# Two heads per table product, and the sum between two layers from loaded rows, in pairs of groups

## The diff under test

Tables: `low` is built for 32 heads of each half at a time and copied by ScalarE into `low_two`, which holds for each head a block of 2 x 32 columns that is zero except where partitions and half agree. One product over all 128 partitions then gives 32 x 64 numbers, the results of two heads; there are 128 such products in place of 256 of half the partitions and half the columns. The low table is finished ahead of the high one, so that ScalarE can copy it meanwhile. The columns in `k_out` are reordered to suit.

Sum between the layers: the expert rows are loaded by plain transfers into `ys` on the sync queue. GpSimd adds `acc` to the scaled rows, VectorE adds the two loaded rows, one after the other. Normalisation factors are computed for two groups at a time, and the order of the halves of the work becomes first 0, 1, 2, second 0, first 3, second 1, 2, 3, by pairs.

```diff
-        low = tmp("low", [P, 2, HH, LO])
+        low = tmp("low", [P, 2, HC, LO])
+        low_two = tmp("low_two", [P, 2, HC, 2, LO])
         high = tmp("high", [P, 2, HH, LO])
-        half_way = tmp("half_way", [P, 8, HC, LO // 2])
+        half_way = tmp("half_way", [P, 4, HC, LO // 2])
...
+        ys = tmp("ys", [P, 4, 2, W])
...
-            all_chunks(sp, chunk_loads)
+            final_chunk, half = all_chunks(sp, chunk_loads)
+            sp.wait_ge(y_stored[1], half * 64)
+            sp.sem_inc(outputs_out, 1)
+            sp.wait_ge(y_stored[0], half * 64 + 64)
+            sp.sem_inc(outputs_out, 1)
+            for g in range(G):
+                if g >= 4:
+                    sp.wait_ge(x1_done, g - 3)
+                for k in range(2):
+                    rows = y_rows[k * B * L + g * W:k * B * L + (g + 1) * W]
+                    sp.dma_start(ys[:, g % 4, k], rows.rearrange("(p b) h -> p (b h)", b=B)).then_inc(y_in[g % 4], 16)
 
...
+            nc.gpsimd.memset(low_two[:], 0.0).then_inc(pool_step, 1)
...
-            def add_first(g):
-
-                pool.wait_ge(acc_ready, g + 1)
-                if g >= 4:
-                    pool.wait_ge(first_in[g % 4], 16 * (g // 4))
-                nc.gpsimd.dma_start(acc[:, g], y_rows[g * W:(g + 1) * W].rearrange("(p b) h -> p (b h)", b=B),
-                                    accum_op=ALU.add).then_inc(first_in[g % 4], 16)
-
-            def add_second(g):
-
-                pool.wait_ge(first_in[g % 4], 16 * (g // 4 + 1))
-                if g >= 4:
-                    pool.wait_ge(second_in[g % 4], 16 * (g // 4))
-                rows = y_rows[B * L + g * W:B * L + (g + 1) * W]
-                nc.gpsimd.dma_start(acc[:, g], rows.rearrange("(p b) h -> p (b h)", b=B),
-                                    accum_op=ALU.add).then_inc(second_in[g % 4], 16)
-
-            def scale_rows(g):
+            for g in range(G):
                 pool.wait_ge(norm1_done, g + 1)
                 nc.gpsimd.tensor_tensor(rows3(g), rows3(g), row(1), ALU.mult).then_inc(scaled_done, 1)
-
-            pool.wait_ge(y_stored[1], half * 64)
-            pool.sem_inc(pool_turn, 1)
-            pool.wait_ge(y_stored[0], half * 64 + 64)
-            pool.sem_inc(pool_turn, 1)
-            for i in range(G + 2):
-                if i < G:
-                    add_first(i)
-                if i >= 2:
-                    add_second(i - 2)
-                    scale_rows(i - 2)
+                pool.wait_ge(scaled_done, 2 * g + 1)
+                pool.wait_ge(acc_ready, g + 1)
+                nc.gpsimd.tensor_tensor(rows3(g), rows3(g), for_batch(acc[:, g]), ALU.add).then_inc(scaled_done, 1)
...
+            def place_low(d):
+
+                act_e.wait_ge(pool_step, 5)
+                act_e.wait_ge(tables_done, 2 * d + 1)
+                if d:
+                    act_e.wait_ge(k_mm_done, 4)
+                for half in range(2):
+                    states = slice(half * N, (half + 1) * N)
+                    last = copy(low_two[states, :, :, half], low[states])
+                last.then_inc(low_placed, 2)
+
             for n in range(6, 16):
                 if n in (8, 12):
                     w0_high(n // 4)
                 spectrum_copy(n)
-            for c in range(KC):
+            place_low(0)
+            for c in range(2):
                 k_copy(c)
-                if c < 2:
-                    for e in range(2 * c + 4, 2 * c + 6):
-                        w0_high(e)
+            for e in range(4, 6):
+                w0_high(e)
+            place_low(1)
+            for c in range(2, 4):
+                k_copy(c)
+            for e in range(6, 8):
+                w0_high(e)
...
+            def first_half(j):
+                root(0, j, root1_done, mid_stats)
+                for g in (2 * j, 2 * j + 1):
+                    normalised(rows3(g), for_batch(ps[:, g % 4]), 0, g, norm1_ready, norm1_done)
+
+            def second_half(j):
+                root(1, j, root2_done, mid_stats2)
+                for g in (2 * j, 2 * j + 1):
+                    normalised(for_batch(xn1[:, g % 2]), rows3(g), 1, g, norm2_ready, xn1_done)
 
             def high_part(g):
                 act_e.wait_ge(xt1_done, g + 1)
                 copy(xt1_hi[:, g], ps[:, 4 + g % 2]).then_inc(xt1_hi_done, 1)
 
-            for i in range(G + LEAD + 1):
-                j, l = i - LEAD, i - LEAD - 1
-                if i < G:
-                    root(0, i, root1_done, mid_stats)
-                if 0 <= j < G:
-                    root(1, j, root2_done, mid_stats2)
-                if l >= 0:
-                    high_part(l)
-                if i < G:
-                    normalised(rows3(i), for_batch(ps[:, i % 4]), 0, i, norm1_ready, norm1_done)
-                if 0 <= j < G:
-                    normalised(for_batch(xn1[:, j % 2]), rows3(j), 1, j, norm2_ready, xn1_done)
+            for j in range(3):
+                first_half(j)
+            second_half(0)
+            first_half(3)
+            for j in range(1, 5):
+                for g in (2 * j - 2, 2 * j - 1):
+                    high_part(g)
+                if j < 4:
+                    second_half(j)
...
+            def times_power(a, b_, x, y, i, hs, flip):
+
+                c, s = (base[:, v, i, hs].unsqueeze(2).broadcast_to(x[:, :, a].shape) for v in (5, 6))
+                t = lambda j: half_way[:, j, :, a]
+                step.mark(tt(t(0), x[:, :, a], c, mul))
+                step.mark(tt(t(2), x[:, :, a], s, mul))
+                v1 = step.mark(tt(t(1), y[:, :, a], s, mul))
+                v2 = step.mark(tt(t(3), y[:, :, a], c, mul))
+                need(v1)
+                step.mark(tt(x[:, :, b_], t(0), t(1), add if flip else sub))
+                need(v2)
+                if flip:
+                    return tt(y[:, :, b_], t(3), t(2), sub)
+                return tt(y[:, :, b_], t(2), t(3), add)
+
+                re, im, g0, g1 = low[:, 0], low[:, 1], high[:, 0, hs], high[:, 1, hs]
+                one, two = slice(0, 1), slice(1, 2)
+                if d:
+                    dve.wait_ge(low_placed, 2)
+                step.mark(nc.vector.memset(re[:, :, one], 1.0))
+                step.mark(nc.vector.memset(im[:, :, one], 0.0))
+                step.mark(nc.vector.tensor_copy(re[:, :, two], base[:, 5, 0, hs].unsqueeze(2)))
+                step.mark(nc.vector.tensor_copy(im[:, :, two], base[:, 6, 0, hs].unsqueeze(2)))
+                step.mark(nc.vector.tensor_copy(g0[:, :, one], CTR[:, hs].unsqueeze(2)))
+                v = step.mark(ts(g1[:, :, one], CTI[:, hs].unsqueeze(2), -1.0, None, mul))
+                for n in range(1, 5):
+                    need(v)
+                    last = times_power(slice(0, 1 << n), slice(1 << n, 2 << n), re, im, n, hs, False)
+                    if n < 4:
+                        v = step.mark(last)
+                    else:
+                        last.then_inc(tables_done, 1)
+                dve.wait_ge(tables_done, 2 * d + 1)
+                    last = times_power(slice(0, 1 << n), slice(1 << n, 2 << n), g0, g1, n + 5, hs, True)
+                    if n < 4:
+                        need(step.mark(last))
+                        last.then_inc(tables_done, 1)
...
             def layer0_sum(g):
-                dve.wait_ge(second_in[g % 4], 16 * (g // 4 + 1))
-                dve.wait_ge(scaled_done, g + 1)
-                tt(rows3(g), rows3(g), for_batch(acc[:, g]), add).then_inc(x1_done, 1)
+                dve.wait_ge(scaled_done, 2 * g + 2)
+                dve.wait_ge(y_in[g % 4], 32 * (g // 4 + 1))
+                tt(rows3(g), rows3(g), for_batch(ys[:, g % 4, 0]), add).then_inc(y_added, 1)
+                dve.wait_ge(y_added, g + 1)
+                tt(rows3(g), rows3(g), for_batch(ys[:, g % 4, 1]), add).then_inc(x1_done, 1)
                 dve.wait_ge(x1_done, g + 1)
                 moments(rows3(g), 1, g, mid_stats2)
...
-            for i in range(G + LEAD + 1):
-                j, l = i - LEAD, i - LEAD - 1
-                if i < G:
-                    residual(i)
-                if 0 <= j < G:
-                    layer0_sum(j)
-                if i < G:
-                    norm_factors(0, i, root1_done, norm1_ready)
-                if 0 <= j < G:
-                    norm_factors(1, j, root2_done, norm2_ready)
-                if l >= 0:
-                    low1(l)
+            def first_half(j):
+                for g in (2 * j, 2 * j + 1):
+                    residual(g)
+                norm_factors(0, j, root1_done, norm1_ready)
+
+            def second_half(j):
+                for g in (2 * j, 2 * j + 1):
+                    layer0_sum(g)
+                    if j:
+                        low1(g - 2)
+                norm_factors(1, j, root2_done, norm2_ready)
+
+            for j in range(3):
+                first_half(j)
+            second_half(0)
+            first_half(3)
```

(85 more changed lines are left out.)

## The program it belongs to

```python
def _s4d_kernel(log_A_real, A_imag, C_re, C_im, log_dt, length):
    ...
    V = jnp.exp(dtA[:, :, None] * l[None, None, :])
    K = 2.0 * jnp.real(jnp.einsum('hn,hnl->hl', Ct, V))     # 128 heads, 64 states, 1024 lags
    return K
...
x = L0_attn_x
xn = _layernorm(x, axis=-1)
x = x + _L0_attn_ref(xn, ...) + _L0_ffn_ref(xn, ...)
xn = _layernorm(x, axis=-1)
x = x + _L1_attn_ref(xn, ...) + _L1_ffn_ref(xn, ...)
return x
```

## Where the time went without the edit

| | before |
|---|---|
| time, median of 3 | 931.84 us (931.76 to 932.21) |
| time of the profiled execution | 932.22 us |
| span of its profile | 930.5 us |
| TensorE (PE) busy | 804.6 us, 86% |
| VectorE (DVE) busy | 631.0 us, 68% |
| ScalarE (ACT) busy | 577.5 us, 62% |
| GpSimd (POOL) busy | 234.7 us, 25% |
| mean granted TensorE clock | 0.908 of full speed |

### Profiler output for the unedited kernel

One profiled execution on the slowest core, in us unless ns is written; L12 is line 12 of the kernel. 1 busy time (PEld: TensorE's weight loads), 2 busy tenths in 40 slices (PEclk: granted clock), 3 DMA queues, 4 the chain that ended last, 5 costly groups with the idle time before them and its releaser, 6 DMA issues.

```text
span 930.5 us, 12854 instructions
## 1 busy us (share of the span) xinstructions
PE 804.6 (86%) x4080; PEld 632.0 (68%) x4080; DVE 631.0 (68%) x1367; ACT 577.5 (62%) x1043; POOL 234.7 (25%) x296
## 2 busy tenths in 40 slices
PE   7965416499879999287999999999999999999997
PEld 7524305366546654186899998888888888888885
DVE  7699600677773557874877775767776777777776
ACT  5741101244434544454665667999999999999985
POOL 0078760037676666519100000000000000000000
PEclk9975555799999999658999999999999999999999
DMA  8534732056655625624000001222112111221222
GB/s 262 198 133 141 218 123 58 24 180 183 183 178 166 195 81 87 110 56 125 1 7 1 1 1 46 49 51 48 46 49 51 47 47 49 50 45 49 47 78 65
DMA packets 79276, 82.03 MB, mean 88 GB/s; under 512 B 10944, under 2 KB 63552, under 8 KB 78976
## 3 DMA queue, kind: packets, MB, share of 16 engines
q1 hardware_dynamic: 68224, 67.52, 25.5%
q0 software_dynamic: 6784, 13.44, 5.8%
q10 hardware_dynamic: 4224, 0.52, 0.4%
HBM read 57.76 MB, written 23.70 MB: 88 GB/s over the span
## 4 chain that ended last, share of the span: by engine, by line
PE 56%; DVE 7%; ACT 3%; issue 2%; DMA 1%; POOL 0%; SPq 0%; ACTq 0%; DVEq 0%
PE ps L1563 17%; PE ps L1565 17%; PE ps L1564 17%; PE ps L1798 3%; PE ps L1673 2%; ACT xn L868 1%; DVE stats L1381 1%; DVE sm L1430 1%; DVE mid L956 1%; DMA wc<-w_split 1%; DVE mid L958 0%; DVE mid L960 0%; DVE xn L1401 0%; DVE pt_lo L1450 0%; PE ps L1824 0%
## 5 line engine op out<-in xcount | busy, mean ns | idle before, releaser
L1536 DVE TENSOR_TENSOR hid_lo<-hid,hid_hi 128x512 fp32r<-128x512 f32 x256 | 176.4, 691 | 86.6 <-ACT hid_hi L935 83.9
L934 ACT ACTIVATE hid<-ps,b_sb 128x512 f32<-128x512 f32 x256 | 178.2, 696 | 21.4 <-PE ps L1565 3.3
L935 ACT ACTIVATE hid_hi<-ps,b_sb 128x512 fp32r<-128x512 f32 x256 | 176.7, 690 | 0.0
L1563 PE MATMUL ps<-hid_hi,w_lo 128*128 128x512 f32 x256 | 100.0, 391 | 1.8 <-DVE hid_lo L1536 1.8
L648 POOL DMA_INDIRECT y_rows<-yo,row_of x76 | 82.1, 1080 | 72.0 <-issue 67.6
L1563 PE MATMUL ps<-xt_hi,w_lo 128*128 (+1 forms) x256 | 100.3, 392 | 0.0
L1565 PE MATMUL ps<-hid_hi,w_hi 128*128 128x512 f32 x256 | 99.7, 389 | 0.0
L1565 PE MATMUL ps<-xt_hi,w_hi 128*128 (+1 forms) x256 | 99.7, 389 | 0.0
L1564 PE MATMUL ps<-xt_lo,w_hi 128*128 (+1 forms) x256 | 99.6, 389 | 0.0
L1564 PE MATMUL ps<-hid_lo,w_hi 128*128 128x512 f32 x256 | 99.6, 389 | 0.0
L606 POOL DMA_INDIRECT x_slots<-xn,slot x64 | 69.5, 1085 | 63.4 <-DVE expert_of L1170 44.2
(11 more groups left out here) (320 smaller groups left out, 1798.9 us busy)
## 6 DMA issues: line engine op xcount, KB each, us to landing
gate_row<-gates_dram SPq DMA_DIRECT2D x64, 256.0 KB, 4.8
wc<-w_split SPq DMA_DIRECT2D x19, 682.0 KB
x_slots<-prod SPq DMA_DIRECT2D x11, 520.0 KB, 11.2
w_split<-wc SPq DMA_DIRECT2D x8, 682.0 KB
xc<-x_slots SPq DMA_DIRECT2D x19, 260.0 KB
acc<-y_rows POOLq DMA_DIRECT2D x16, 256.0 KB, 6.3
acc<-w SPq DMA_DIRECT2D x16, 256.0 KB, 2.8
wd<-w SPq DMA_DIRECT2D x19, 192.0 KB
```

Source lines behind the costliest of these rows:

```text
L934: nc.scalar.activation(hid1[:, u % 4], ps[:, u % 4], ACT.Gelu_apprx_tanh, bias=b1_sb[:, u:u + 1])
L935: nc.scalar.activation(hid1_hi[:, u % 4], ps[:, u % 4], ACT.Gelu_apprx_tanh, bias=b1_sb[:, u:u + 1]).then_inc(hid1_done, 1)
L1536: tt(hid1_lo[:, u % 4], hid1[:, u % 4], hid1_hi[:, u % 4].bitcast(F32), sub).then_inc(hid1_lo_done, 1)
L1563: mm(dst, a_lo, b_hi, start=first, stop=False)
```

## Measured

The kernel now needs 1.1% more time.

The change brought no gain: 941.09 us in the median of 42 runs (936.06 to 945.23), against 937.65 us (924.11 to 943.41) for the kernel before in the same sessions, and 1.0111 times the kernel before, 95% interval 1.0097 to 1.0124. Ratios in this document leave out runs that took over 1.5% longer than the fastest of the same kernel; in this one these are 21 of the 42 runs of the kernel before (938.47 to 943.41 us), so that it holds the change against the other 21 alone (924.11 to 936.84 us), while the ratio of the two medians, over all runs, is 1.0037. The two profiled executions, 932.22 us before and 938.96 us after, have spans of 930.5 and 937.2 us, 6.7 us apart; what follows compares them.

What follows compares the result with a forecast made beforehand. Two stretches were taken to set the time: table products holding up the chunk loop, and VectorE's work on groups in the second. 932 - 13 - 4 = 915 us; range 895 to 929 us; chance of faster 0.87.

Steps and rivals of the forecast that it cites:

- That leaves some 8 us less work after 139 us: First stretch, table products before the chunk loop: halved products leave about 8 us less work after GpSimd's scatter ends.
- The upper bound of the gain (36 us): First stretch: if all products finish before the scatter ends, the loop starts at about 150 us, not 186: up to 36 us.
- the copy at 100.36 us: Kernel before, table products: this copy was taken to end the first quarter of the heads; the next came at 140.72 us.
- The price of the low table's copies: First stretch, ScalarE: new copying of the low table costs 2.3 us a copy, 4.6 us for each half.
- The second stretch: Between the layers, 8.11 us for two groups on VectorE: an earlier pair and transfers no longer holding GpSimd gain 4 us.
- The strongest way to the other side: Second quarter unfinished at 139 us adds the 4.6 us copy, and pairs serialise the second stretch: 937 us; slower 0.08.
- forecast 13: First stretch, table products up to the chunk loop: 13 us gained as likeliest.
- where the forecast had nothing: Behind the second stretch: nothing should take the gain back, as TensorE stays full.
- the prediction had supposed that it does: First stretch: TensorE seems fed slowly while GpSimd's scatter runs; products speed up when it ends at about 139 us.

## Review

### Why the prediction was wrong

The forecast was 915 us, a gain of 17 us; measured was no gain but a small loss: 941.09 against 937.65 us by the medians, ratio 1.0111 (1.0097 to 1.0124).

**Main cause: the gain was lost in the sync queue.** The change also moved ScalarE's splitting of the weights of experts 6 and 7 behind the last copies of the table products. Their stores stand in the sync queue ahead of the load of K, and that queue's program is one list of waits and transfers: while it waited for these stores to land, K's load stood behind them. K was copied out 10.2 us earlier than before (140.45 against 150.70 us), but its reload left at 153.22 us, as late as before (153.09 us), landed in 6.7 us instead of 3.4 us, and TensorE waited 20.1 us for it instead of 6.5 us. The chunk loop began 4.6 us later. With these two splits put back ahead of the copies, and nothing else, the loop began 14.0 us earlier and the median fell from 941.09 to 925.95 us (the kernel before took 941.08 us on that chip); with only this order put into the kernel before, that one took 949.81 us, 1.0098 times its time (1.0077 to 1.0119). The Trainium skill, page "DMA: Bandwidth & Descriptors", section "Two DMAs through the same engine are not ordered", advises to let the issuing engine wait for the semaphore of the first transfer before it issues a dependent one. That is what this queue does with the split weights, and the trace shows its price: the wait also held K's load for 9.6 us (143.65 us without it, 153.22 us with it), though K doesn't depend on the weights. (The two executions had K out of ScalarE at 141.25 and 140.45 us.)

**The step that failed.** "That leaves some 8 us less work after 139 us" took an earlier end of the products for an earlier start of the loop. The products did end earlier, by 10.2 us, but the loop began 4.6 us later. What stood between K in DRAM and K in SBUF was never looked at, nor the two lines of the diff that move the splits. The upper bound of the gain (36 us) failed in the same way: it had the loop begin at about 150 us if all products got through before the scatter ended. With both orders mended they did, in the profiled execution (the last one out at 127.30 us), and the loop began at 162.60 us, since between the transposed K and the loop there still lay 26.8 us of work on K and the first chunk.

**A miscount.** The prediction took the copy at 100.36 us in the kernel before for the end of the first quarter of the heads. It was the end of the second; the first quarter's last copy is this one:

```profile
88.71 0.59 ACT L713 ACTIVATE prod<-ps 32x512 f32<-32x512 f32 x1 [3.64 <-remote]
```

So by 100 us both kernels had half the heads out, the changed one 4.0 us earlier (96.36 us). Its third quarter came at 115.40 us and its last at 139.38 us. That the forecast 8 us came near the 10.2 us is therefore in part luck.

**The price of the low table's copies.** Forecast were 4.6 us for each half; two copies took 3.81 us. The first half's were hidden behind VectorE's `high` table, for which TensorE waited 6.3 us. For the second half's TensorE stood still for 8.8 us, since ScalarE makes them only behind the copies of the products before and behind the splitting of the weights of experts 4 and 5:

```profile
PE ps L1660 <- ACT low_two L702: 8.8, 1, 8.8
```

What these 8.8 us cost at the end isn't shown: 79 of the 128 product records behind them (each product shows as two) ran through in 6.9 us, and the rest then trickled until 139.9 us.

**The second stretch.** Forecast was a gain of 4 us, measured a loss of 3.3 us (76.70 to 79.95 us from the inverse transform to the attention). VectorE's part went the forecast way but was smaller: its last low part begins 72.59 us into the stretch before (417.95 - 345.36) and 70.72 us after (419.19 - 348.47), 1.9 us gained in all, although a pair takes 8.78 us instead of 8.11 us. What the prediction left out was TensorE's order: with the logits of a pair behind the transpositions of the next one, four groups of logits remain at the end instead of two, 24 products of 0.213 us more, 5.1 us. With the logits put behind their own pair the stretch took 74.95 us, 5.0 us less. Of this 2.0 us were lost again in the attention, where the granted clock stayed at the lower level (0.50) for 10 us instead of rising in the first 5 us, and the median fell by 2.5 us, to 938.61 us.

**The strongest way to the other side**, 937 us, came close to the time but not to the cause. Its condition, the second quarter unfinished at 139 us, was not met: that quarter was copied at 96.36 us, and the low table's copies came at 99.31 us. That pairs lengthen the second stretch was right, though on TensorE and not on VectorE.

**The idea of the change** is not what costs. With both orders mended (the two splits ahead of the last copies, the logits behind their own pair) it took 917.05 us, 0.9767 times the kernel before (0.9702 to 0.9833). That this is near the forecast of 915 us is partly luck: two of the four runs took 922.9 us and two 910.5 and 911.2 us. In the profiled one of these the loop began 22.7 us earlier than in the kernel before (forecast 13), the second stretch gained 1.5 us (forecast 4), and 3.3 us were lost behind it, where the forecast had nothing.

### What to carry to other kernels

When a change makes one producer earlier, follow its data through the queue that moves it: list what stands ahead of that transfer in the queue's program, and when each of these waits ends. Read every moved line of a diff, also those that look like housekeeping: two copies, of 1.44 us together, delayed the loop by 14 us here. When work is put into pairs or larger blocks, count what each engine has left behind the last item, since the tail grows with the block.

### What the runs showed that was not expected

The table products run at two very different rates. Each product shows as two matmul records. In the changed kernel 79 records took 6.9 us from 103.2 to 110.1 us, and the next 49 took 29.8 us to 139.9 us, with idle times that no semaphore explains ("issue", up to 1.8 us at a time). GpSimd's scatter ran all through the first of these stretches and in the second until 135.9 us, so the scatter alone does not set the rate; the prediction had supposed that it does. It may take part: in the kernel before, whose last scatter ended at 136.5 us, 42 records ran in the 38.6 us up to 139.0 us and 185 in the next 11.2 us. The loss to "issue" in the products was 38.6 us in the profile before (20.1 + 18.5), 24.8 us after, 19.1 us with the weights early, 23.2 us with the logits in their own pair, 9.5 us with both edits and 44.7 us (22.9 + 21.8) in the kernel before with the weights late. The times of the kernel before (about 932 and 941 us) and of the kernel with both edits (about 911 and 923 us) lie apart by some 10 us, those of the changed kernel do not; that the rate of the products makes this difference is argued and not tested. What holds TensorE up there stays open.
